# Clearing the adjacency diagonal only in the blocks that hold it: a graph kernel on one Trainium2 core

**Trace summary.** One profiled execution on the slowest core, in us unless ns is written; L12 is line 12 of the kernel. 1 busy time (PEld: TensorE's weight loads), 2 busy tenths in 40 slices (PEclk: granted clock), 3 DMA queues, 4 the chain that ended last, 5 costly groups with the idle time before them and its releaser, 6 DMA issues.

```text
span 3107.8 us, 21806 instructions
## 1 busy us (share of the span) xinstructions
PE 2231.5 (72%) x5969; PEld 943.9 (30%) x5969; DVE 2110.0 (68%) x2456; ACT 1636.6 (53%) x1518; POOL 222.2 (7%) x176
## 2 busy tenths in 40 slices
PE   4665245444489999999976699600288885999998
PEld 3111122211134444444432344300022222444443
DVE  7996999999959888889856555578688885100000
ACT  0002888888867777777746334367566764100000
POOL 1001422224300000000000000000000000000000
PEclk9997677777789999999997799855699997999999
DMA  7994657766533333323130388689755553888995
GB/s 255 347 346 188 230 221 266 270 257 237 212 145 100 103 104 126 108 95 109 41 135 0 109 283 272 202 343 381 268 193 193 178 190 104 275 289 276 301 297 170
DMA packets 216691, 638.57 MB, mean 205 GB/s; under 512 B 10650, under 2 KB 15050, under 8 KB 181418
## 3 DMA queue, kind: packets, MB, share of 16 engines
q1 hardware_dynamic: 210560, 606.87, 56.5%
q0 software_dynamic: 6064, 30.92, 2.6%
HBM read 631.26 MB, written 6.49 MB: 205 GB/s over the span
## 4 chain that ended last, share of the span: by engine, by line
PE 53%; DVE 18%; issue 16%; ACT 8%; DMA 3%; DVEq 1%; SPq 0%; POOL 0%; ACTq 0%; POOLq 0%
PE bank L611 21%; PE bank L493 13%; DVE arena L1343 7%; PE bank L684 7%; PE bank L736 4%; DVE arena L1623 2%; ACT arena L1025 2%; ACT arena L1062 2%; DMA arena<-in_adj 2%; DVE arena L1193 1%; PE bank L741 1%; PE bank L576 1%; DVE arena L1208 1%; PE bank L599 1%; PE bank L631 1%
## 5 line engine op out<-in xcount | busy, mean ns | idle before, releaser
L611 PE MATMUL bank<-arena 128*128 128x512 f32 x1536 | 661.3, 593 | 13.4 <-DVE arena L1428 13.4
L1343 DVE CUSTOM_DVE_ANT_0 arena<-arena 128x2048 f32<-128x2048 bf16 x192 | 461.6, 2451 | 25.4 <-ACT arena L838 12.8
L493 PE MATMUL bank<-arena 128*128 128x512 f32 x1024 | 448.9, 598 | 34.4 <-ACT arena L1088 32.8
L576 PE MATMUL bank<-arena 128*128 128x512 f32 x512 | 251.4, 650 | 307.5 <-ACT arena L845 252.1
L1428 DVE TENSOR_TENSOR arena<-arena 128x2048 f32<-128x2048 f32 x192 | 433.1, 2283 | 4.0 <-ACT arena L880 2.1
L838 ACT ACTIVATE arena<-arena,nmx 128x2048 f32<-128x2048 f32 x192 | 384.2, 2001 | 90.1 <-DVE nmx L1343 80.5
L611 PEld LDWEIGHTS bank<-arena 128*128 128x128 f32 x1536 | 292.5, 190 | 381.9 <-issue 381.7
L880 ACT ACTIVATE arena<-arena 128x2048 f32<-128x2048 f32 x128 | 244.4, 1910 | 142.6 <-DVE arena L1417 142.6
L1656 DVE TENSOR_TENSOR arena<-arena,bank 128x512 f32 x8 | 5.5, 687 | 438.7 <-PE bank L507 438.7
L736 PE MATMUL bank<-arena 128*128 128x512 f32 x512 | 240.3, 613 | 72.0 <-DVE arena L1623 72.0
L493 PEld LDWEIGHTS bank<-arena 128*128 128x128 f32 x1024 | 194.4, 191 | 277.4 <-issue 276.6
(11 more groups left out here) (234 smaller groups left out, 2402.3 us busy)
## 6 DMA issues: line engine op xcount, KB each, us to landing
arena<-in_adjT SPq DMA_DIRECT2D x384, 1024.0 KB, 5.5
arena<-in_adj SPq DMA_DIRECT2D x192, 1024.0 KB, 5.5
arena<-e_d POOLq DMA_DIRECT2D x6, 1024.0 KB, 10.9
arena<-nm_d POOLq DMA_DIRECT2D x6, 1024.0 KB, 6.8
arena<-gat_d POOLq DMA_DIRECT2D x6, 1024.0 KB, 8.6
arena<-in_x SPq DMA_DIRECT2D x4, 512.0 KB, 6.8
hT_d<-arena POOLq DMA_DIRECT2D x1, 2048.0 KB, 6.6
sup_d<-arena POOLq DMA_DIRECT2D x8, 256.0 KB, 6.2
```

Source lines behind the costliest of these rows:

```text
L493: last = pe.matmul(banks[0][:], stationary[:, B * g + b, :], groups[g][:, b, :], start=(g == 0 and b == 0), stop=(g == G - 1 and b == B - 1))
L576: last = pe.matmul(banks[2][:], H[:, t, :], groups[4 + g % 4][:, b, :], start=(t == 0), stop=(t == T - 1))
L611: last = pe.matmul(banks[B * half + b][:], hW[:, t, h * C:(h + 1) * C], probs[k % 4][:, b * CH:(b + 1) * CH], start=(t == 0 and h == 0), s ...
L1343: v.tensor_tensor_reduce(logits[k % 3], mask, e_row, FAR_UNIT, FAR, ALU.add, ALU.min, nmx[:, k:k + 1]).then_inc(S["logits_ready"], 1)
```

**Old kernel.**

| what | value |
|---|---|
| median of 3 runs | 3103.7 us (3103.25 to 3104.72) |
| the profiled execution, its own time | 3109.43 us |
| span of the profiled execution | 3107.8 us |
| mean granted TensorE clock | 0.885 |
| DVE busy, share of the span | 68% |
| PE busy, share of the span | 72% |
| POOL busy, share of the span | 7% |

**Task.**

```
hW      = h @ W                                   # three heads
hp, hm  = (adj0 > 0) @ hW, (adj0 < 0) @ hW        # edge values
e_plus, e_minus = leaky_relu of [hp, hm] @ a and of [hm, hp] @ a
att     = softmax over rows of where(adj0 > 0, e_plus, where(adj0 < 0, e_minus, -9e15))
heads   = (att * adj0) @ hW, mean over three heads
support = adj0 @ h
out     = diag(adj) * (gru_edge(support, h) + gru_node(heads, h))
```

**Change tried.**

`not_i` shrinks to its one block with zeros on the diagonal, 128 x 128. In the edge pass DVE multiplies only when g = q (8 times instead of 64), and its loop over q is written out. In the maximum pass POOL keeps 8 of its 64 multiplications of groups, one per block q, and the 32 of half rows leave POOL altogether: DVE now does them in parts 0 and 3, for an even tile and the odd one after it together, ahead of the even tile. For that DVE waits, at every even tile of all four parts, for both half rows to have landed. PE's loop over q is written out; PE waits for each group's load itself, and for POOL (`diagonal_ready`) only at g = q. POOL's store of the `support` block moves behind its clear.

```diff
-        not_i = sb("not_i", [P, 15 * P], BF16)
+        not_i = sb("not_i", [P, P], BF16)
...
-            for dst, src in ((ident[:], ident_in), (gwT, gatWT), (ga[:], gata), (not_i[:], notI_in)):
+            for dst, src in ((ident[:], ident_in), (gwT, gatWT), (ga[:], gata), (not_i[:], notI_in[:, 7 * P:8 * P])):
...
-                for part in (2 * half, 2 * half + 1):
-                    with pool.Fori(0, 2) as i:
-                        for g in range(G):
-                            n = 16 * (used[PASS_MAX] + 4 * part + g // 4 + 1)
-                            if part in (0, 3):
-                                pool.wait_ge(loaded[g % 4], i * 32 + n)
-                                settle(pool, "pool_settled")
-                                d = ring_all[:, bass.ds(i * (G * P) + (g % 4 * SLOT + g * P), P)]
-                                pool.tensor_tensor(d, d, not_i[:, 7 * P:8 * P], ALU.mult).then_inc(S["blocks_cleared"], 1)
...
-                            pool.tensor_tensor(d, d, m, ALU.mult).then_inc(S["support_group_ready"], 1)
...
+                for q in range(B * half, B * half + B):
+                    pool.wait_ge(loaded[4 + q % 4], 16 * (used[PASS_MAX] + 2 * q + q // 4 + 1))
+                    d = diagonal_blocks(4 + q % 4)
+                    pool.tensor_tensor(d, d, not_i[:].unsqueeze(1).broadcast_to([P, B, P]), ALU.mult).then_inc(S["diagonal_ready"], 1)
+                    if q:
+
+                        pool.wait_ge(S["support_copied"], q + 1)
+                        pool.dma_start(sup_d[:, q * CH:(q + 1) * CH], sup_c).then_inc(S["support_stored"], 16)
...
-            with pe.Fori(0, Q) as q:
+            for q in range(Q):
 
                 pe.wait_ge(S["support_copied"], q + 1)
                 for g in range(G):
-
-                    pe.wait_ge(S["support_group_ready"], q * G + (g + 1))
+                    pe.wait_ge(loaded[4 + g % 4], 16 * (used[PASS_MAX] + 2 * q + g // 4 + 1))
+                    if g == q:
+                        pe.wait_ge(S["diagonal_ready"], q + 1)
...
-            with dve.Fori(0, Q) as q:
-                ch.enter(q, G)
+            for q in range(Q):
                 for g in range(G):
                     dve.wait_ge(loaded[g], q * 16 + 16)
-                    clear_diagonal(q, g, ch)
+                    if q == g:
+                        d = diagonal_blocks(g)
+                        ch(v.tensor_tensor(d, d, not_i[:].unsqueeze(1).broadcast_to([P, B, P]), ALU.mult))
...
-                        dve.wait_ge(loaded[g % 4], i * 32 + 16 * (used[PASS_MAX] + 4 * part + g // 4 + 1))
+                        for k in (g, g + 1) if g % 2 == 0 else ():
+                            dve.wait_ge(loaded[k % 4], i * 32 + 16 * (used[PASS_MAX] + 4 * part + k // 4 + 1))
+                            if on_diagonal:
+                                settle(dve, "dve_settled")
+                                d = ring_all[:, bass.ds(i * (G * P) + (k % 4 * SLOT + k * P), P)]
+                                v.tensor_tensor(d, d, not_i[:], ALU.mult).then_inc(S["blocks_cleared"], 1)
                         if on_diagonal:
                             dve.wait_ge(S["blocks_cleared"], i * G + (2 * G * half + g + 1))
-
                         if g % 2:
                             dve.wait_ge(S["no_edge_ready"], i * (G // 2) + (G * part + (g + 1) // 2))
...
-                    link(v.tensor_tensor(d, d, not_i[:, 7 * P:8 * P], ALU.mult))
+                    link(v.tensor_tensor(d, d, not_i[:], ALU.mult))
```

More of the change, by code:

```diff
@@ L219, in build @@
         names = """const_loaded edges_sloped src_second_broadcast hw_turned hw_turn_copied sums_copied
-            support_group_ready first_dst_loaded first_loaded second_broadcast x_added gru_scaled ln_factors
+             first_dst_loaded first_loaded second_broadcast x_added gru_scaled ln_factors
             squares_ready dve_chain signed_chain plain_chain edges_scaled blocks_cleared edge_cols_copied
-            ln_var ln_sd h_ready tiles_turned turn_copied u_ready v_ready v_copied v19_ready masks_ready
+            ln_var ln_sd h_ready tiles_turned turn_copied u_ready v_ready v_copied v19_ready masks_ready diagonal_ready
             support_copied support_stored edges_summed edges_ready edges_stored edge_cols_turned flag_ready
@@ L1209, in _ @@
                         .then_inc(S["masks_ready"], 1)
-            ch.leave(Q)
             dve.wait_ge(S["const_loaded"], 16 * N_LOADS)
```

**Estimate beforehand.** DVE was taken to set the pace in the edge and maximum passes. Gains of 30.5 us up to the edge pass's end and 15.3 in the maximum pass, together 45.8, take the median 3103.7 to 3058 us; range 3042 to 3078.

**Outcome.** Faster: a run takes 1.7% less time than it did.

The changed kernel takes 3051.6 us (median of 4 runs, 3050.7 to 3054.51); the kernel before takes 3104.21 (4 runs, 3103.25 to 3109.55). The ratio is 0.9829, with a 95% interval from 0.9812 to 0.9846. The forecast was 3058, so 6 us of the gain were not foreseen.

A forecast was written before the change was run, and what follows sets the result against it.

The forecast's parts named there:

- moved clears: Maximum pass: 32 clears of 128 x 128 come to DVE, 0.93 us a pair, costing 15 us (9 to 22).
- Small load: Kernel start: loading 448 KB less of not_i saves 1.2 us (nothing to 2).
- Edge pass: Edge pass: ends at 219 us, the later of DVE and loads; 30.5 us gained together with the small load.
- DVE's own limit: Edge pass: comparisons, 8 clears and 9.8 us of block-end waits for PE would let DVE end at 216.5 us.
- The Trainium skill's 358 GB/s: Edge pass: by this rule loads take 2.93 us a MB, the pass ends near 230, some 11 us less gain.
- POOL's contention: Maximum pass: POOL's multiplications cost DVE 40.3 us; removing 88 of 96 saves 35.3, at 0.63 us per larger one.
- Stand at tile 4: Maximum pass: DVE waits at tile 4 for tile 5's late half row in seven blocks, 5 us (nothing to 14).
- Sum of the pass: Maximum pass: 35.3 us gained, less 15 for clears and 5 for the added wait, gives 15.3.
- The loads do bind the edge pass: Rival, edge pass: loads stay at 347 GB/s, first part gains 14 us instead of 30.5, 3074 us; chance 0.17.
- The long passes were POOL's doing: Rival, maximum pass: DVE's long passes have another cause than POOL, so it only pays 20 us, 3093; chance 0.07.
- The pairing's waits: Rival, maximum pass: odd half rows late at every even tile, 32 waits; 3133 us at 2.5 us each; chance 0.04.
- more is hidden: Rival, both passes: clears fit DVE's gaps, tile 5 is in time, loads reach DVE's 216.5; 59 us gained, 3045; chance 0.09.

The follow-up runs named there:

- edge half: The kernel before with only the new edge pass (8 clears on DVE, loop written out; 480 KB mask and maximum pass as before): 3074.15 us, ratio 0.9893.
- half with the old edge pass: The changed kernel with the old mask and the old edge loop, so only the maximum pass is new: 3078.35 us, ratio 0.9911 of the kernel before.

**Why the prediction was right, step by step.**

The sign, the two places of the gain and their causes came out; the size was some 7 us too low, 45.8 against 52.3 by the stage starts, and nearly all of that is one term, the moved clears. By the stage starts, 29.4 us were won before the maximum pass where 30.5 were predicted, and 22.9 in it where 15.3 were.

- **Small load.** 1.2 us predicted, none shown. The load alone takes 7.7 to 8.1 us where it took 8.3 to 8.6, but it lands at 16.5 to 17.4 us in ten traces with the small mask and at 17.0 to 17.4 in three with the large, and the edge half with the large mask gains as much before the maximum pass (29.2).
- **Edge pass.** A group without the clear takes DVE 2.28 us as forecast (55.99 to 57.13 to 58.27 for the first two comparisons). The pass was to end at 219 by the loads and ended at 219.97; the rate was to be 384 GB/s and was 387 to 392. The choice of 384 over 347 was the one that mattered here. That 219 came so close is partly luck, for two errors cancel: at 387 GB/s the 57 loads take 154.4 us and not 155.6, but the last group is there only at about 216.9, so the start of the stream took some 2 us that the sum lacked. The term for DVE's own limit was too large: 9.8 us of waits for PE at seven block ends were expected, and 1.7 appeared (1.03 at 117.61 us, 0.63 at 203.63). Only at the last four block ends can the loads be the reason; at the first three DVE still ran at its own pace, and one of them made it wait. The 1.88 us a group were read from products at the slower of PE's two paces. After the change PE runs part of the groups at the faster one, at 120.03 us in 1.03 us, and so also at the first block end (77.22), where DVE did not wait. The run without clears shows that the loads bind; by how much, none shows.
- **The Trainium skill's 358 GB/s.** By that figure the pass would have ended near 230; the trace of the changed kernel disagrees again, now over 120 us at a stretch. The Trainium skill's Perfetto Trace Analysis, section "Roofline", calls that figure the share of a core when both cores of a pair read, and lets a single core reach about 120% of it. 387 to 392 are 108 to 109%, which agrees; what a second core would do here, no run shows.
- **POOL's contention.** Predicted was that 35.3 of 40.3 us go. What is left is (2304 - 2289) x 192 = 2.9 us and (1247 - 1224) x 32 = 0.7 (1224 being the comparison's mean in the half with the old edge pass), 3.6 us, so 36.7 went. The 0.63 us a multiplication, which rested on the guess that the 32 small ones cost nothing, came out as 0.60 when they were put back. The pair of tiles read as free of POOL was not quite: a multiplication begins at 470.18, 1.4 us before its end. The 15.65 us stand all the same, since three other pairs off the diagonal took 15.64 to 15.65.
- **Moved clears.** This term was mis-sized: 15 us predicted, 0.53 x 16 = 8.5 measured. The durations were right (292 ns for 280). But 0.93 a pair assumed that the comparison waits 0.2 to 0.3 us for the clears' writes, a figure read from the fused pass behind its comparison, and 0.1 of address work. Neither appeared. In code the comparison waits for the even tile's clear alone and begins 0.45 us after it, while the second clear still runs; and with one clear for both tiles, where nothing stands between, it begins 0.04 us after the clear's end. Why the fused pass stands 0.3 us behind its comparison and the comparison not behind its clear, no run shows.
- **Stand at tile 4.** 5 us predicted, 5.3 us at L1312 (four stands, 0.90 to 1.64 us, in the blocks off the diagonal; two more of 0.7 and 0.6 at the clears), and 5.0 us of the pass, twice, when DVE waits for its own half row alone. The place was right too. The lead of half row 1 was read too short, 13 us for 17.6 (490.17 to the block's first comparison at 507.78), which speaks for the reading and not against it.
- **Sum of the pass.** 36.7 - 8.5 - 5.3 = 22.9, which is what the stage starts give. That it agrees to a tenth is luck, since the 8.5 rest on one pair; by the others it lies between 7.5 and 9.6.
- **Rivals.** The loads do bind the edge pass, but at 387 GB/s and not at 347. The long passes were POOL's doing. The pairing's waits are the one stand predicted, and no more. Of "more is hidden" the clears' part came true (9 us there, 8.5 measured), and the other two parts did not.

The profiled executions differ by 58.3 us, 6 more than the heads pass shows. These 6 arise in stages that the change doesn't touch, and the profiled run of before lay 5 us over its median, so they are most likely the spread of single runs and no part of the gain.

**What to carry to other kernels.**

An engine that is idle 93% of the time can still cost its neighbour: look for one operation whose mean lies above its median, and see in the timeline what runs beside the long ones. When work is taken from the engine that paces a stream, look at the GB/s that the same load reached elsewhere in the same trace, for that is where the stage will stop. A small operation put on the pacing engine costs its spacing in the timeline; a wait to be added to it has to be read from the same two operations, for the 0.2 to 0.3 us read behind another operation were 0.04 here.

**What was not expected of the hardware.**

Over the edge pass as a whole, the clock that the profile shows as granted and the pace of the matrix products don't go together. Before, it read 1.00, and the products' mean was 621 ns; after, it reads 0.63 and the mean is 549. PE's timeline after has both paces in neighbouring groups:

```profile
120.03 0.39 PE L523 MATMUL bank<-arena 128*19 128x512 bf16 x1 [0.82 <-DVE arena L1189]
...
120.25 0.38 PE L523 MATMUL bank<-arena 128*19 128x512 bf16 x1
...
123.02 0.60 PE L523 MATMUL bank<-arena 128*19 128x512 bf16 x1 [1.96 <-DVE arena L1189]
...
123.41 0.63 PE L523 MATMUL bank<-arena 128*19 128x512 bf16 x1
...
123.84 0.63 PE L523 MATMUL bank<-arena 128*19 128x512 bf16 x1
```

Products of one line, 512 columns each, follow one another at 0.22 us in the first group and at 0.43 in the second, that is 2.3 and 1.2 columns a nanosecond, which fits the levels of 2.4 and 1.2 GHz. Read in short stretches, the clock of the kernel after agrees with this group by group: it reads 1.00 from 120 to 121 us and 0.50 from 123 to 125, and 0.63 is the mean of both. What does not fit is the kernel before. There every group from 59 to 231 us runs at 0.43 while the clock reads 1.00 throughout, so in that stretch the reading can't be the clock that PE had; why stays open. Ahead of the slower group above PE had stood 1.96 us, but the group at 77.22 ran at 0.22 after a stand of 1.89, so the stand alone doesn't decide. The slower pace cost nothing at the end of the pass, since the loads bind there.

Also unexpected was how little the collision with POOL depends on how long POOL seems busy: 56 multiplications fill 116.6 us of POOL's time, and cost DVE 33.8.
